# An LSTM encoder and decoder: the cell from one product of two pairs and a plain sum, chunks of 8 steps, gate o in its own bank

**Profiler page.** The page is one execution under the profiler, slowest core; times in us unless marked ns, Lnnn a source line. Parts: engine busy times, 40 slices in busy tenths (PEclk is TensorE's granted clock), DMA queues, the critical chain, the costliest instruction groups (busy, mean ns, idle before and its releaser), DMA issues. The chain is left out here.

```text
span 4296.5 us, 136120 instructions
## 1 busy us (share of the span) xinstructions
PE 3358.3 (78%) x46409; PEld 2057.4 (48%) x46409; DVE 3339.2 (78%) x23280; ACT 1759.9 (41%) x9834; POOL 86.3 (2%) x131
## 2 busy tenths in 40 slices
PE   6888788888788888888887587777778777777777
PEld 2232366666566666666666344444444444444443
DVE  5767799999999999999999666676666766666675
ACT  3333344444444444444444333333333333333333
POOL 7000000000000000000000000000000000000000
PEclk8888755555555555555555577666776666777667
DMA  3000000000000000000000000000000000000000
GB/s 83 15 20 20 9 3 3 3 3 3 3 3 3 3 3 3 3 3 3 3 3 3 4 5 5 6 6 7 6 5 5 6 7 6 7 5 7 5 7 6
DMA packets 49505, 32.47 MB, mean 8 GB/s; under 512 B 37661, under 2 KB 46877, under 8 KB 48806
## 3 DMA queue, kind: packets, MB, share of 16 engines
q1 hardware_dynamic: 48806, 23.77, 2.1%
HBM read 15.37 MB, written 8.39 MB: 6 GB/s over the span
## 5 line engine op out<-in xcount | busy, mean ns | idle before, releaser
L727 PE MATMUL bank<-enc_hi,u_lo 128*128 128x16 f16 x8192 | 563.4, 179 | 366.8 <-DVE enc_hi L775 363.5
L727 PEld LDWEIGHTS bank<-enc_hi,u_lo 128*128 128x128 f16 x8192 | 377.4, 107 | 729.0 <-DVE enc_hi L775 729.0
L727 PE MATMUL bank<-ring_hi,u_lo 128*128 128x16 f16 x4096 | 275.1, 177 | 443.3 <-DVE ring_hi L775 431.4
L727 PEld LDWEIGHTS bank<-ring_hi,u_lo 128*128 128x128 f16 x4096 | 181.4, 103 | 903.9 <-DVE ring_hi L775 879.3
L730 PE MATMUL bank<-enc_lo,u_hi 128*128 128x16 f16 x8192 | 563.7, 179 | 6.4 <-DVE enc_lo L781 0.2
L752 DVE SCALAR_TENSOR_TENSOR planes_dec<-tanh_fi_dec,cell_one_dec 128x32 f32<-128x32 f32 x1024 | 198.3, 194 | 420.8 <-ACT tanh_fi_dec L738 410.4
L727 PE MATMUL bank<-enc_hi,u_hi 128*128 128x16 f16 x8192 | 520.2, 174 | 0.0
L738 ACT ACTIVATE tanh_fi_dec<-bank 128x32 f32<-128x32 f32 x1024 | 202.5, 198 | 711.9 <-PE bank L730 711.9
L745 ACT ACTIVATE tanh_cell_fwd<-scanned_fwd 128x16 f32<-128x16 f32 x1024 | 222.2, 217 | 519.7 <-DVE scanned_fwd L760 519.7
L745 ACT ACTIVATE tanh_cell_bwd<-scanned_bwd 128x16 f32<-128x16 f32 x1025 | 222.4, 217 | 515.2 <-DVE scanned_bwd L760 515.2
L745 ACT ACTIVATE tanh_cell_dec<-scanned_dec 128x16 f32<-128x16 f32 x1024 | 221.8, 217 | 440.2 <-DVE scanned_dec L760 440.2
(11 more groups left out here) (273 smaller groups left out, 8046.8 us busy)
## 6 DMA issues: line engine op xcount, KB each, us to landing
g_rows<-tok_d_gamma_batched_dram SPq DMA_DIRECT2D x8, 512.0 KB, 6.6
x_rows<-in_x_dram SPq DMA_DIRECT2D x16, 256.0 KB, 3.0
kept_h<-tok_ln_h SPq DMA_DIRECT2D x32, 128.0 KB, 2.1
res<-kept_h SPq DMA_DIRECT2D x32, 128.0 KB
out_dram<-sums SPq DMA_DIRECT2D x32, 128.0 KB
raw_wd<-in_L_attn_Wd_dram SPq DMA_DIRECT2D x2, 256.0 KB
raw_experts<-in_L_ffn_W_dram SPq DMA_DIRECT2D x2, 256.0 KB
raw_u<-in_L_attn_Uf_dram SPq DMA_DIRECT2D x1, 256.0 KB
```

The source lines that it names most:

```text
L727: nc.tensor.matmul(z[g], w[:, g, :], h_hi, start=False, stop=False, skip_group_check=True)
```

**Timings so far.**

| what | value |
|---|---|
| median of 3 runs | 4297.12 us |
| the profiled execution, its own time | 4298.29 us |
| its span | 4296.5 us |
| PE, busy | 3358.3 us (78%) |
| DVE (VectorE), busy | 3339.2 us (78%) |
| ACT (ScalarE), busy | 1759.9 us (41%) |
| granted TensorE clock, encoder (1000 to 1500 us) | 0.50 |
| granted TensorE clock, decoder (3000 to 3500 us) | 0.70 |
| instructions | 136120 |

**Task.**

```python
def step(carry, xw):
    h, c = carry
    z = xw + h @ U
    i, f, g, o = jnp.split(z, 4, axis=-1)
    i = jax.nn.sigmoid(i)
    f = jax.nn.sigmoid(f)
    g = jnp.tanh(g)
    o = jax.nn.sigmoid(o)
    c = f * c + i * g
    h = o * jnp.tanh(c)
    return ((h, c), h)
...
h_fwd = _lstm(x @ Wf + bf, Uf, reverse=False)
h_bwd = _lstm(x @ Wb + bb, Ub, reverse=True)
latent = jnp.concatenate([h_fwd, h_bwd], axis=-1)
rep = jnp.broadcast_to(latent[:, None, :], (x.shape[0], x.shape[1], 2 * H))
dec = _lstm(rep @ Wd + bd, Ud, return_sequences=True)
return dec @ Wo + bo
```

**Patch.** The tanh of i, f and g is one activation over 48 contiguous columns of one bank; o has a bank and an activation of its own. The cell is stored beside i, f, g, so one product (i+1, f+1) times (g, cell) gives both terms, and a tensor_tensor addition in place of a scan over interleaved pairs gives twice the cell. As three gates of 16 steps don't fit in a bank, a chunk has 8 steps; a fill is still three matmuls of 128 columns, now one gate over 8 steps. The order of the gate matmuls is i, f, g, o; the factor out_gate now waits for the activation of o.

```diff
+STEPS = 8
+CHUNKS = T // STEPS
+SLOT_GATE = (I_, F_, G_, O_)
...
+def gate_banks(m, k):
+    ifg = m.bank[k][:, 0:STEPS * 3 * B].rearrange("p (t g b) -> p t g b", t=STEPS, g=3)
+    return ifg, m.bank[k + 1][:, 0:STEPS * B].rearrange("p (t b) -> p t b", t=STEPS)
...
-        self.tanh_fi = sb(f"tanh_fi_{name}", [P, 2, B], F32)
-        self.planes = sb(f"planes_{name}", [P, 3, B, 2], F32)
-        self.scanned = sb(f"scanned_{name}", [P, B, 2], F32)
-        self.cell_one = sb(f"cell_one_{name}", [P, 2, B], F32)
-        self.out_gate, self.tanh_cell, self.h = (
-            sb(f"{part}_{name}", [P, B], F32) for part in ("out_gate", "tanh_cell", "h"))
-        (self.s_z_fi, self.s_z_go, self.s_t_fi, self.s_t_go, self.s_terms, self.s_out_gate, self.s_scan,
+        self.ifg_cell = sb(f"ifg_cell_{name}", [P, 4, B], F32)
+        self.terms = sb(f"terms_{name}", [P, 2, B], F32)
+        self.twice_cell, self.tanh_o, self.out_gate, self.tanh_cell, self.h = (
+            sb(f"{part}_{name}", [P, B], F32) for part in ("twice_cell", "tanh_o", "out_gate", "tanh_cell", "h"))
+        (self.s_z_ifg, self.s_z_o, self.s_t_ifg, self.s_t_o, self.s_terms, self.s_out_gate, self.s_twice,
          self.s_cell, self.s_tanh_cell, self.s_hi, self.s_h, self.s_lo) = (sem(f"{s}_{name}") for s in (
-             "z_fi", "z_go", "t_fi", "t_go", "terms", "out_gate", "scan", "cell", "tanh_cell", "hi", "h", "lo"))
+             "z_ifg", "z_o", "t_ifg", "t_o", "terms", "out_gate", "twice", "cell", "tanh_cell", "hi", "h", "lo"))
     def start(self, nc, own):
-        own.link(nc.vector.memset(self.planes[:], 0.0))
-        own.link(nc.vector.memset(self.scanned[:], 0.0))
-        own.link(nc.vector.memset(self.cell_one[:, 1, :], 1.0))
-        nc.vector.memset(self.cell_one[:, 0, :], 0.0).then_inc(self.s_cell, 1)
-def pe_gates(nc, pe, m, c, n, h_hi, h_lo, fi, go):
-    z = (fi[:, 0, :], fi[:, 1, :], go[:, 0, :], go[:, 1, :])
+        own.link(nc.vector.memset(self.twice_cell[:], 0.0))
+        nc.vector.memset(self.ifg_cell[:, 3, :], 0.0).then_inc(self.s_cell, 1)
+def pe_gates(nc, pe, m, c, n, h_hi, h_lo, ifg, o):
+    z = (ifg[:, 0, :], ifg[:, 1, :], ifg[:, 2, :], o)
     pe.wait_ge(c.s_hi, n + 1)
     for w in (m.u_lo[c.d], m.u_hi[c.d]):
-        for g in range(4):
-            nc.tensor.matmul(z[g], w[:, g, :], h_hi, start=False, stop=False, skip_group_check=True)
+        for k, g in enumerate(SLOT_GATE):
+            nc.tensor.matmul(z[k], w[:, g, :], h_hi, start=False, stop=False, skip_group_check=True)
     pe.wait_ge(c.s_lo, n + 1)
-    for g in range(4):
-        last = nc.tensor.matmul(z[g], m.u_hi[c.d][:, g, :], h_lo, start=False, stop=True, skip_group_check=True)
-        if g == I_:
-            last.then_inc(c.s_z_fi, 1)
-    last.then_inc(c.s_z_go, 1)
-def act_gates(nc, act, c, n, fi, go):
-    act.wait_ge(c.s_z_fi, n + 1)
-    nc.scalar.activation(c.tanh_fi[:], fi, ACT.Tanh, scale=1.0 / Z_SCALE).then_inc(c.s_t_fi, 1)
-    act.wait_ge(c.s_z_go, n + 1)
-    nc.scalar.activation(c.planes[:, 0:3:2, :, 0], go, ACT.Tanh, scale=1.0 / Z_SCALE).then_inc(c.s_t_go, 1)
+    for k, g in enumerate(SLOT_GATE):
+        last = nc.tensor.matmul(z[k], m.u_hi[c.d][:, g, :], h_lo, start=False, stop=True, skip_group_check=True)
+        if g == G_:
+            last.then_inc(c.s_z_ifg, 1)
+    last.then_inc(c.s_z_o, 1)
+def act_gates(nc, act, c, n, ifg, o):
+    act.wait_ge(c.s_z_ifg, n + 1)
+    nc.scalar.activation(c.ifg_cell[:, 0:3, :], ifg, ACT.Tanh, scale=1.0 / Z_SCALE).then_inc(c.s_t_ifg, 1)
+    act.wait_ge(c.s_z_o, n + 1)
+    nc.scalar.activation(c.tanh_o[:], o, ACT.Tanh, scale=1.0 / Z_SCALE).then_inc(c.s_t_o, 1)
 def act_cell(nc, act, c, n):
-    act.wait_ge(c.s_scan, n + 1)
-    nc.scalar.activation(c.tanh_cell[:], c.scanned[:, :, 1], ACT.Tanh, scale=0.5).then_inc(c.s_tanh_cell, 1)
+    act.wait_ge(c.s_twice, n + 1)
+    nc.scalar.activation(c.tanh_cell[:], c.twice_cell[:], ACT.Tanh, scale=0.5).then_inc(c.s_tanh_cell, 1)
 def dve_terms(nc, dve, c, n):
-    dve.wait_ge(c.s_t_fi, n + 1)
+    dve.wait_ge(c.s_t_ifg, n + 1)
     dve.wait_ge(c.s_cell, n + 1)
-    nc.vector.scalar_tensor_tensor(c.planes[:, 0:2, :, 1], c.tanh_fi[:], 1.0, c.cell_one[:], ALU.add, ALU.mult
+    nc.vector.scalar_tensor_tensor(c.terms[:], c.ifg_cell[:, 0:2, :], 1.0, c.ifg_cell[:, 2:4, :], ALU.add, ALU.mult
                                    ).then_inc(c.s_terms, 1)
-def dve_scan(nc, dve, c, n):
+def dve_sum(nc, dve, c, n):
     dve.wait_ge(c.s_terms, n + 1)
-    dve.wait_ge(c.s_t_go, n + 1)
-    pairs = lambda z: z.rearrange("p b two -> p (b two)")
-    nc.vector.tensor_tensor_scan(pairs(c.scanned[:]), pairs(c.planes[:, 1]), pairs(c.planes[:, 0]), 0.0,
-                                 ALU.mult, ALU.add).then_inc(c.s_scan, 1)
-def dve_rest(nc, dve, c, scans):
-    nc.vector.tensor_scalar(c.out_gate[:], c.planes[:, 2, :, 0], 1.0, 0.5 * X_SCALE, ALU.add, ALU.mult
+    nc.vector.tensor_tensor(c.twice_cell[:], c.terms[:, 0, :], c.terms[:, 1, :], ALU.add).then_inc(c.s_twice, 1)
+def dve_rest(nc, dve, c, n, sums):
+    dve.wait_ge(c.s_t_o, n + 1)
+    nc.vector.tensor_scalar(c.out_gate[:], c.tanh_o[:], 1.0, 0.5 * X_SCALE, ALU.add, ALU.mult
                             ).then_inc(c.s_out_gate, 1)
-    dve.wait_ge(c.s_scan, scans)
-    nc.vector.tensor_scalar(c.cell_one[:, 0, :], c.scanned[:, :, 1], 0.5, None, ALU.mult).then_inc(c.s_cell, 1)
+    dve.wait_ge(c.s_twice, sums)
+    nc.vector.tensor_scalar(c.ifg_cell[:, 3, :], c.twice_cell[:], 0.5, None, ALU.mult).then_inc(c.s_cell, 1)
...
-        banks = [[[m.bank[4 * d + 2 * p + j][:].rearrange("p (g t b) -> p g t b", g=2, t=CH) for j in range(2)]
-                  for p in range(2)] for d in range(2)]
+        banks = [[gate_banks(m, 4 * d + 2 * p) for p in range(2)] for d in range(2)]
         def at(d, step):
-            p, s = divmod(step, CH)
-            s = CH - 1 - s if d else s
-            return [z[:, :, s, :] for z in banks[d][p]]
+            q, s = divmod(step, STEPS)
+            ifg, o = banks[d][q % 2]
+            s = STEPS - 1 - s if d else s
+            return ifg[:, s], o[:, s]
         with nc.Block() as block:
             @block.tensor
             def _(pe):
-                def fill(d, p, unit, col):
-                    g, half = divmod(unit, 2)
-                    z = banks[d][p][g // 2][:, g % 2, half * CH // 2:(half + 1) * CH // 2, :]
-                    nc.tensor.matmul(z, m.w_hi[d][:, g, :], m.xs[:, bass.ds(col, HALFCH)],
-                                     start=(unit % 4 == 0), stop=False, skip_group_check=True)
-                    nc.tensor.matmul(z, m.w_lo[d][:, g, :], m.xs[:, bass.ds(col, HALFCH)],
+                def fill(d, q, k):
+                    g = SLOT_GATE[k]
+                    ifg, o = banks[d][q % 2]
+                    z = ifg[:, :, k, :] if k < 3 else o
+                    first = COLS + STEPS * B * (CHUNKS - 1 - q if d else q)
+                    nc.tensor.matmul(z, m.w_hi[d][:, g, :], m.xs[:, bass.ds(first, STEPS * B)],
+                                     start=(k in (0, 3)), stop=False, skip_group_check=True)
+                    nc.tensor.matmul(z, m.w_lo[d][:, g, :], m.xs[:, bass.ds(first, STEPS * B)],
                                      start=False, stop=False, skip_group_check=True)
                     nc.tensor.matmul(z, m.lstm_bias[d][:, GATE_FROM[g], :], m.ones3[:],
                                      start=False, stop=False, skip_group_check=True)
                 for d in range(2):
-                    for unit in range(8):
-                        fill(d, 0, unit, COLS + (NCH - 1) * COLS * d + (unit % 2) * HALFCH)
-                for i in range(NCH // 2):
-                    for step in range(2 * CH):
-                        p, s = divmod(step, CH)
-                        for d in range(2):
-                            fi, go = at(d, step)
-                            pe_gates(nc, pe, m, ch[d], 2 * CH * i + step, h[d][0][:], h[d][1][:], fi, go)
-                            if s % 2 == d:
-                                unit = s // 2
-                                col = (unit % 2) * HALFCH + (COLS * (NCH - 1 - p) - 2 * COLS * i if d else
-                                                            COLS * (2 + p) + 2 * COLS * i)
-                                fill(d, 1 - p, unit, col)
+                    for k in range(4):
+                        fill(d, 0, k)
+                for step in range(T):
+                    q, s = divmod(step, STEPS)
+                    for d in range(2):
+                        pe_gates(nc, pe, m, ch[d], step, h[d][0][:], h[d][1][:], *at(d, step))
+                        if s % 2 == d and q + 1 < CHUNKS:
+                            fill(d, q + 1, s // 2)
...
-                for i in range(NCH // 2):
-                    for step in range(2 * CH):
-                        n = 2 * CH * i + step
-                        for d in range(2):
-                            late = 1 - d
```

(53 more changed lines are left out.)

**Effect.** Run time went down by 2.3%.

The changed kernel took 4197.39 us, the median of 4 runs (4196.8 to 4198.39), against 4296.76 us for the kernel before on the same chip: a ratio of 0.977 (95% interval 0.9753 to 0.9787), 99 us less. A second time, on another chip, it took 4189.93 us against 4294.89 us, 0.9755 (0.9741 to 0.9768).

What follows compares the result with a forecast made beforehand. Latency in two recurrences of 1024 steps each was taken to bound the kernel: 4297 us less 72 (encoder) and 10 (decoder) gives 4215 us, 8 times in 10 between 4178 and 4262 us.

Steps and rivals of the forecast that it cites:

- The sum saves 50 ns: Encoder on VectorE: the sum takes 175 ns for the scan's 225, up to 0.05 us in 2048 half steps, 102 us.
- The path through TensorE: Encoder's second loop: 0.07 us slack, then binding at about 1.73 us a step; 0.07 us saved in 1024 steps, 72 us.
- 0.03 us for the third gate's matmul: First gate activation waits for three of four low matmuls instead of two, about 0.03 us more.
- 0.01 us for 48 columns: First gate activation covers 48 columns instead of 32, an estimated 0.01 us more.
- The decoder, 10 us: Decoder's single chain, without slack: 0.05 us won by the sum, 0.04 us given back to the gates, 10 us.
- The fills and the chunks: Gate fills keep their number and shape, so no term in the forecast sum.
- The other side: Gate activation and third gate cost 0.10 us a pass, not 0.04: encoder gain gone, decoder +0.05 us, about 4350 us; slower 0.05.

**Why the prediction was right, and where its parts were off.**

The prediction was 4215 us with a range of 4178 to 4262, faster by 82 us. It measured 4197.39 us, faster by 99 us. The main cause is the one it named: two recurrences of 1024 steps bound the kernel, and the plain sum over 16 columns is 50 ns shorter than the scan over 32 (175 for 225 ns) and stands in the loop that sets the step. With the scan put back alone in the changed kernel the time rose to 4340.95 us, a ratio of 1.0131 to the kernel before where the changed kernel has 0.977, and the encoder's median step (from one product of a chain to its next) from 1.740 to 1.807 us.

**The sum saves 50 ns, in every half step of the encoder.** Right: 225 to 175 ns, and between the scan's or the sum's start and that of the tanh of the cell 0.26 became 0.21 us. In the encoder the two chains share VectorE. Its own order, added up from the medians of its start times without any wait, would give a step of 1.718 us after (0.859 us a half step).

**The path through TensorE, from the hidden state over the matmuls and the activation of the gates to the product, takes part of it back.** Right in kind and nearly in size: the prediction put the step at 1.73 us after 1.80 us, 0.07 us saved; the median step went from 1.812 to 1.740 us, 0.072 us saved, 74 us over the encoder against the 72 us forecast. The terms: 0.03 us for the third gate's matmul (measured 0.25 to 0.28 us from the low matmuls to the activation), 0.01 us for 48 columns (measured 198 to 210 ns). Releasing the gates one matmul (0.033 us) later cost the encoder 0.040 us a step, so this path is the bound after the change, if only just. The 0.022 us between 1.718 and 1.740 us is what it takes. Splitting the activation in two delayed the gates by 0.066 us and lengthened the step by 0.107 us; of this the second 0.033 us of delay cost 0.067 us. Once the path clearly binds, a delay is paid in both half steps.

**What the prediction missed in the encoder.** Its sum had only the undisturbed step. Of the 84 us won there, about 10 us are time above the median step, 31.3 us before and 20.7 us after. VectorE is held at every 128th instruction of its stream; the change takes one of ten instructions from each half step, one that only waits for a second semaphore. With that one wait put back alone, on a semaphore already set, the kernel took 4206.68 us where the changed kernel took 4189.93 us on the same chip, and the time above the median rose from 20.8 to 33.5 us. The holds became rarer by a tenth, 144 for 160, which is worth about 3 us. The rest is that each costs less, 0.13 for 0.19 us on average, because of where it falls: before, the holds came by turns at five instructions of the step, four of which lengthen it by 0.18 to 0.33 us; after, at nine, three of which have time to spare and cost nothing. With the wait put back the holds came at five again and cost 0.20 us on average. No design stands behind this part of the gain; it hangs on the number of instructions in a step.

**The decoder, 10 us.** Measured 15.1 us, and near only by luck. In the usual step 0.05 us was to be won and 0.04 us given back; the median step fell by 0.019 us, which over 1024 steps would be 19 us. With the scan put back, that is with the gates' part of the change and without the sum's, the decoder took 64 us more than before. The prediction had 0.04 us a step for this, 41 us. What it left out is the clock and TensorE's backlog. The decoder's loop body has 32 steps, in which the granted TensorE clock goes from full speed (2.4 GHz) to half (1.2 GHz) and back. In each body some steps are set by TensorE's work for the experts and did not move at all: the longest takes 2.333 us before and after. In the step after those, the 24th of the body, the time even rose from 1.904 to 2.059 us on average. So bodies without a long stretch at half clock went only from 58.16 to 58.03 us, 4 us in all. The other 10 us come from 4 bodies of about 60.7 us that the profile before has, in which the granted clock stayed at half speed for 44 us or more instead of 34; after there is none. That number changes with the run and the chip: with chunks of 8 alone, on another chip, there was one such body and the decoder took 1857.1 us, only 4 us more than the changed kernel's.

**The fills and the chunks.** Said to bring nothing; with the chunks of 8 alone the ratio was 0.9994 (0.9984 to 1.0003).

**The other side.** As its strongest way to a slower kernel the prediction named 0.10 us a pass for the wider activation and the third gate. It was 0.035 us in the decoder's median step (1.753 us before, 1.788 us with the scan put back). A kernel that puts i, f and g into two activations shows how near that side was: 4391.63 us, 1.0248 times the kernel before.

VectorE's durations can be read against the Trainium skill, "Vector Engine (DVE) Microarchitecture Reference", section "Measured stream behaviour on trn2". It gives 1.04 ns for a column plus about 75 ns an instruction, so an estimated 17 ns for 16 columns. The trace agrees for the product against the sum (192 and 175 ns, 32 and 16 columns) and not for the scan: the scan over 32 columns is 50 ns above the sum over 16, and 33 ns above the product over as many columns. By the Trainium skill's figures the product and the sum would take an estimated 108 and 92 ns. The durations in the trace are longer; the distances between starts fit, 0.09 us from the high half of the hidden state to the whole and 0.11 to 0.12 us from the product to the low half.

**What to carry to other kernels.**

In a recurrence of short instructions, list every loop that returns to the same instruction with its slack: a saving in one is worth only as much as the slack of the next, here 1.740 us instead of 1.718. Where two chains share an in-order engine, a late instruction also holds back what stands behind it, and a delay can be paid in each half. Count the instructions that only wait, too: one of ten on the bound engine was worth 17 us in 4200, and most of that by where the periodic holds then fell. So a gain or a loss of some 0.4% can come with any edit that changes the number of instructions in a step.

**What was not expected of the hardware.**

VectorE was held at one place in every 128 of its instructions. A hold lengthened the encoder's step by 0.19 us on average before the change and by 0.13 us after, at most by 0.35 us, and by nothing where the held instruction had time to spare. After each hold in the encoder before, a packet of 8192 bytes started on an instruction queue 0.64 to 0.95 us later.

The time of a decoder body of 32 steps comes in two sizes, about 58 or 59 and 61 us, by how long the granted clock stays at half speed (34 to 38 us, or 41 to 48 us). Kernels with longer steps had more of the long ones: 4 before, 0 after, 10 with the gates released one matmul later, 22 with the scan in the place of the sum, 24 with two activations. Thus the scan's 50 ns a step cost 79 us in the decoder, where 1024 times 50 ns is 51 us.
